# One DMA transpose per attention head instead of two, and a one-operation sine product in the rotation

### Which function is being tuned?

```python
def _rope(x, cos, sin):
    xr, xi = (x[..., 0::2], x[..., 1::2])
    c, s = (cos[None, None], sin[None, None])
    out = jnp.stack([xr * c - xi * s, xr * s + xi * c], axis=-1)
    return out.reshape(x.shape)
...
q = _layernorm(q, q_norm_w, q_norm_b)
k = _layernorm(k, k_norm_w, k_norm_b)
q = _rope(q, cos, sin)
k = _rope(k, cos, sin)
k = jnp.repeat(k, rep, axis=1)
v = jnp.repeat(v, rep, axis=1)
scores = jnp.einsum('bhqd,bhkd->bhqk', q, k) / math.sqrt(D)
causal = jnp.tril(jnp.ones((S, S), bool))
scores = jnp.where(causal[None, None], scores, -jnp.inf)
attn = jax.nn.softmax(scores, axis=-1)
out = jnp.einsum('bhqk,bhkd->bhqd', attn, v)
```

### What was edited?

The high and the low half of a head's probabilities are laid side by side in one row of 2 x keys columns, where before each half had a fixed place of 1024 columns. One DMA transpose, issued when the low half is there, turns the whole row, where before each half had its own, issued when that half was there. The values' matmuls read the low half from block i + 1 on. In the rotation, the sine product is one VectorE operation over 512 columns that reads the two 64-column parts of each head in reversed order, where before it was two operations of 256 columns.

```diff
-        ph = ph_words.bitcast(F16).rearrange("p (b v n) -> p b v n", b=2, v=2)
+        ph = ph_words.bitcast(F16).rearrange("p (b n) -> p b n", b=2)
...
-        PT = PT_words.bitcast(F16).rearrange("p (b v j t) -> p b v j t", b=3, v=2, j=NT)
+        PT = PT_words.bitcast(F16).rearrange("p (b j t) -> p b j t", b=3, j=2 * NT)
...
-        early_halves = [ph[:, b, v, 0:512] for b in range(2) for v in range(2)]
+        early_halves = [ph[:, b, v * T:v * T + 512] for b in range(2) for v in range(2)]
...
         def p_landed(eng, n):
-            eng.wait_ge(p_turned[n % 3], 32 * (n // 3 + 1))
+            eng.wait_ge(p_turned[n % 3], 16 * (n // 3 + 1))
...
-                for v, ready in enumerate((p_hi, p_lo)):
-                    sp.wait_ge(ready, n + 1)
-                    sp.dma_start_transpose(PT[:, b, v, 0:i + 1, :], ph[:, n % 2, v, 0:keys(n)]).then_inc(p_turned[b], 16)
+                sp.wait_ge(p_lo, n + 1)
+                sp.dma_start_transpose(PT[:, b, 0:2 * (i + 1), :], ph[:, n % 2, 0:2 * keys(n)]).then_inc(p_turned[b], 16)
...
-                        last = mm(ps, v[:, j, a, g * DH:(g + 1) * DH], PT[:, n % 3, b, j, :],
+                        last = mm(ps, v[:, j, a, g * DH:(g + 1) * DH], PT[:, n % 3, b * (i + 1) + j, :],
...
-                ac(ph[:, n % 2, 0, 0:keys(n)], pr[:, n % 2, 0:keys(n)], ACT.Copy,
+                ac(ph[:, n % 2, 0:keys(n)], pr[:, n % 2, 0:keys(n)], ACT.Copy,
...
-                stt(ph[:, n % 2, 1, 0:keys(n)], pr[:, n % 2, 0:keys(n)], rinv[:, n % 4:n % 4 + 1],
-                    ph[:, n % 2, 0, 0:keys(n)], ALU.mult, ALU.subtract).then_inc(p_lo, 1)
+                stt(ph[:, n % 2, keys(n):2 * keys(n)], pr[:, n % 2, 0:keys(n)], rinv[:, n % 4:n % 4 + 1],
+                    ph[:, n % 2, 0:keys(n)], ALU.mult, ALU.subtract).then_inc(p_lo, 1)
...
-                    tt(t2[:, :, 0:64], by_head(ps)[:, :, 64:128], table(rope_S[:, qk, 0:64]), ALU.mult)
-                    tt(t2[:, :, 64:128], by_head(ps)[:, :, 0:64], table(rope_S[:, qk, 64:128]),
-                       ALU.mult).then_inc(is_drained(job), 1)
+                    tt(t2.rearrange("p h (r d) -> p h r d", r=2), by_head(ps).rearrange("p h (r d) -> p h r d", r=2)[:, :, ::-1, :],
+                       table(rope_S[:, qk, :]).rearrange("p h (r d) -> p h r d", r=2), ALU.mult).then_inc(is_drained(job), 1)
```

### What did one profiled run look like?

One profiled execution on the slowest core, in us unless ns is written; L12 is line 12 of the kernel. 1 busy time (PEld: TensorE's weight loads), 2 busy tenths in 40 slices (PEclk: granted clock), 3 DMA queues, 4 the chain that ended last, 5 costly groups with the idle time before them and its releaser, 6 DMA issues.

```text
span 826.6 us, 14996 instructions
## 1 busy us (share of the span) xinstructions
PE 685.2 (83%) x5108; PEld 489.1 (59%) x5108; DVE 592.0 (72%) x1266; ACT 437.8 (53%) x1187; POOL 310.4 (38%) x403
## 2 busy tenths in 40 slices
PE   4998998687964656857988988998989999999984
PEld 4546665547921435634755755765766676677663
DVE  4367798345745777566877877988888898897643
ACT  1472222114423656666567477577667677757611
POOL 3002676240066634543743642633633553230000
PEclk9897999687996787998998999999999999999997
DMA  9200340433536232223334454556565676768700
GB/s 349 93 0 0 104 178 1 125 115 118 168 103 185 42 81 69 60 58 67 74 81 82 84 100 85 96 114 100 110 113 116 122 116 143 123 123 141 147 7 7
DMA packets 223020, 82.69 MB, mean 100 GB/s; under 512 B 201217, under 2 KB 217701, under 8 KB 222944
## 3 DMA queue, kind: packets, MB, share of 16 engines
q1 hardware_dynamic: 221024, 78.63, 41.7%
q0 software_dynamic: 768, 2.06, 0.8%
q10 hardware_dynamic: 1152, 1.05, 0.4%
HBM read 29.30 MB, written 4.19 MB: 41 GB/s over the span
## 4 chain that ended last, share of the span: by engine, by line
PE 19%; DVE 16%; SPq 8%; DMA 8%; issue 6%; ACT 5%; POOL 4%; DVEq 0%; ACTq 0%; POOLq 0%
PE psum L631 19%; DMA arena<-arena 8%; SPq L592 5%; SPq L601 3%; DVE arena L1533 3%; DVE arena L1542 2%; ACT arena L1108 1%; POOL arena L1801 1%; ACT arena L1119 1%; DVE arena L1598 1%; DVE arena L1640 1%; DVE arena L1587 1%; DVE arena L1588 1%; POOL dtb L1826 1%; DVE arena L1586 1%
## 5 line engine op out<-in xcount | busy, mean ns | idle before, releaser
L631 PE MATMUL psum<-arena 128*128 128x128 f16 (+6 forms) x4600 | 630.9, 297 | 99.5 <-DMA arena<-arena 56.8
L631 PEld LDWEIGHTS psum<-arena 128*128 128x128 f16 (+1 forms) x4600 | 428.1, 125 | 271.8 <-issue 98.0
L1119 ACT ACTIVATE arena<-arena 128x128 f16<-128x128 f32 (+7 forms) x128 | 99.5, 777 | 142.2 <-DVE arena L1538 105.0
L1542 DVE SCALAR_TENSOR_TENSOR arena<-arena 128x128 f16<-128x128 f32 (+7 forms) x128 | 114.0, 891 | 50.0 <-ACT arena L1119 49.0
L1533 DVE TENSOR_REDUCE arena<-psum 128x1 f32<-128x128 f32 (+7 forms) x128 | 95.3, 745 | 14.8 <-PE psum L631 14.4
L1108 ACT ACTIVATE arena<-psum,arena 128x128 f32<-128x128 f32 (+7 forms) x128 | 93.9, 733 | 8.0 <-DVE arena L1533 7.9
L1164 ACT ACTIVATE arena<-psum 128x128 f32<-128x128 f32 x160 | 41.6, 276 | 9.5 <-PE psum L631 9.5
L1699 POOL TENSOR_TENSOR arena<-arena,half_neg 128x4 f32<-128x4 f32 x40 | 42.9, 1072 | 3.3
L1697 POOL TENSOR_SCALAR ln_t<-ln_mv 128x1 f32<-128x1 f32 x32 | 6.1, 190 | 101.3 <-DVE ln_mv L1245 99.7
L1821 POOL TENSOR_TENSOR arena<-arena 128x512 f32<-128x512 f32 x24 | 38.4, 1599 | 14.3 <-DVE arena L1588 14.0
L1826 POOL TENSOR_TENSOR dtb<-arena,route 128x512 f16<-128x512 f32 x21 | 24.4, 1163 | 51.1 <-ACT route L1172 51.1
(11 more groups left out here) (195 smaller groups left out, 852.0 us busy)
## 6 DMA issues: line engine op xcount, KB each, us to landing
arena<-in_W SPq DMA_DIRECT2D x16, 352.0 KB, 7.8
arena<-in_wqkv SPq DMA_DIRECT2D x20, 256.0 KB, 2.7
arena<-arena SPq DMA_TRANSPOSE x262, 2.5
arena<-in_wmod SPq DMA_DIRECT2D x2, 1536.0 KB, 12.2
arena<-in_W SPq DMA_DIRECT2D x8, 256.0 KB, 3.5
arena<-in_wo SPq DMA_DIRECT2D x1, 2048.0 KB, 8.8
arena<-in_W_in SPq DMA_DIRECT2D x1, 1156.0 KB, 11.8
x<-in_x SPq DMA_DIRECT2D x1, 1024.0 KB, 6.0
```

Source lines behind the costliest of these rows:

```text
L631: return nc.tensor.matmul(out, lhsT=lhsT, rhs=rhs, start=start, stop=stop)
L1119: ac(ph[:, n % 2, 0, 0:keys(n)], pr[:, n % 2, 0:keys(n)], ACT.Copy, scale=rinv[:, n % 4:n % 4 + 1]).then_inc(p_hi, 1)
L1542: stt(ph[:, n % 2, 1, 0:keys(n)], pr[:, n % 2, 0:keys(n)], rinv[:, n % 4:n % 4 + 1], ph[:, n % 2, 0, 0:keys(n)], ALU.mult, ALU.subtract).t ...
```

### What were the times without the change?

| | |
|---|---|
| median of 3 runs | 825.4 us |
| profiled execution, own time | 828.53 us |
| its span | 826.6 us |
| TensorE / VectorE / ScalarE / GpSimd busy | 83% / 72% / 53% / 38% of the span |

### Did it help?

The edit saved 2.5% of the run time.

| | before | after |
|---|---|---|
| median | 825.06 us (4 runs) | 805.85 us (4 runs, 803.14 to 808.75) |
| profiled execution's span | 826.6 us | 804.4 us |
| mean granted clock of TensorE | 0.924 | 0.936 |
| issues of probability transposes | 256 | 128 |

The ratio of after to before is 0.9747, with a 95% interval of 0.9698 to 0.9797: 2.5% faster, about 20 us.

What follows compares the result with a forecast made beforehand. The prediction saw attention bound by the path from ScalarE and VectorE through SyncE's queue and DMA to TensorE. Its terms, -20 + 8 - 2 = -14 us, softened to -12 us, gave 813 us, range 800 to 831.

Steps and rivals of the forecast that it cites:

- the queue's term: SyncE's queue in attention: 128 fewer transpose issues, half of the chain's 41 us of issue time let go, -20 us.
- the bound in the path: Attention, about 270 to 790 us: probabilities pass ScalarE, VectorE, SyncE's queue, DMA, TensorE; no engine full early.
- the 41 us of issue time on the chain of waits: Probability transposes at L592: issuing them takes 5% of the span on the chain that ended last.
- The second term: Transposes: high half no longer travels while VectorE makes the low one; some 40 later landings, about 8 us more.
- softened to -12: Sum of -14 us cut to -12 us because ScalarE and VectorE still wait for each other.
- The landings: Probability transposes: double the columns land 0.2 us later at the small end, 0.5 us for the largest.
- the forecast 2 us: Rotation on VectorE: one sine product at 686 ns saves 6 us over 40 times, about 2 us counting.
- The way to a slower kernel: SyncE's queue: issue cost follows columns, nothing saved, high half loses its head start; 845 us, chance of slower 0.16.

### Why was the prediction right in direction and range, and too small in the queue's term?

The main cause of the 2.5%: SyncE's queue was nearly full of issues in the attention, each holding it for about 1.24 us, and in the first query tiles TensorE and ScalarE waited for the transposes in it; the change removes 128 of the issues. The runs show it in both directions. With one transpose per head as the only change the kernel took 0.9767 of the time before. With one spare, useless transpose issued per head behind the real one, the changed kernel went from 805.85 us to 834.86 us, or from 0.9747 to 1.0104 of the kernel before, while the real transposes landed after 3.0 us at the median in both. The queue's own idle time from 270 to 400 us says the same: 23.4 us before, 65.4 us after, 16.9 us with the spare issue.

- Where the time goes: the prediction saw the bound in the path from ScalarE over VectorE and SyncE's queue to TensorE, and that holds. TensorE's wait on the probability transposes fell from 44.9 to 23.3 us and ScalarE's from 36.9 to 17.5 us.
- The step that failed is a size, the queue's term. It was put at -20 us, by letting half of the 41 us of issue time on the chain of waits go. The runs put it higher in two ways. With both halves turned after the low half, two issues per head took 845.36 us and one took 805.85 us: by the ratios to the kernel before, 1.0205 - 0.9747 = 0.0458 of 825 us, about 38 us, which holds also what a head's own second issue puts off. With the spare issue, which puts off only what stands behind it, 1.0104 - 0.9747 = 0.0357, about 29 us. The likely reason is that the share of the chain does not hold what a full queue does to the transposes behind: those of q and k, and the next head's, start late too. The issues of q and k went from 3% to 1% of the chain, though their number stayed the same.
- The queue's idle time alone would not have sized it. It was as low from 550 to 700 us, 26.3 us of 150, where little came back. Of TensorE's 44.9 us of waiting for these transposes 29.0 us lay before 400 us, and there the gain is.
- The second term, the lost head start of the high half, was put at +8 us, as later landings alone, some 40 of 0.2 us, a number taken from no row. The term's size stays open. Of the kernels with as many issues as before in which both halves wait for the low one, the one with two issues for the head's own halves is 2.05% slower than the kernel before, about 17 us, and the one with the merged transpose and a spare issue 1.04%, about 9 us; both have the shorter sine product too.
- The terms add up to the measured change either way, -37.8 + 16.9 or -29.5 + 8.6 = -20.9 us, but they must, since each pair leads from the kernel before to the changed one by way of the same third kernel. The prediction had -20 + 8 - 2 = -14 us, softened to -12; measured are some 20. By the first pair of terms, two misses of opposite sign brought the forecast that near, and that is luck; by the second, only the queue's term is off by much.
- The landings: 0.2 us more was expected for double the columns, and 0.5 us for the largest. At the small end there was none (2.3 us at the median in both, 270 to 400 us); at the large end, from 700 us on, it was 0.9 us (2.8 to 3.7 us). The change gave nothing in the last two query tiles, which took 71.9 and 62.7 us before and 71.9 and 63.4 us after. The later landing is not shown to be the reason: the spare issue cost only 0.8 and 0.6 us in these tiles, and TensorE's wait there was short before, too.
- The sine product was priced right as an operation, 681 ns against 686 ns forecast. On the time it gave 0.16% alone, with an interval from -0.36% to +0.05%, so the forecast 2 us can be neither shown nor ruled out.
- The way to a slower kernel, that an issue's cost follows its columns, did not come about: 1.314 us at the median for twice the columns, against 1.236. It holds a little at the large end, 1.598 against 1.256 us.
- The forecast was softened because ScalarE and VectorE wait for each other. That wait is there: ScalarE waited for the reciprocal on VectorE 105.0 us before and 106.2 us after. No run shows what it costs. It did not keep the gain small; the gain was larger than forecast.

TensorE's granted clock rose with the gain, from 0.95 to 1.00 from 400 to 500 us, where 1.00 is the higher of its two levels, 2.4 GHz, throughout. It does not explain the gain, which is there at an equal mean clock: with one transpose per head as the only change one execution at 0.928 took 809.89 us, and the five executions of the kernel before at 0.928 to 0.930 took 826.56 to 830.28 us.

The Trainium skill, "DMA: Bandwidth & Descriptors", section "Rules for kernel authors", advises to coalesce many small transfers, since under 64 KB one pays mostly overhead. The trace agrees on the overhead: in the first tiles twice the bytes land in the same 2.3 us. A profit shows further up too: the third query tile, where each half was 96 KB, went from 61.0 to 54.7 us.

### What carries over to other kernels?

When a DMA queue's issues appear in the chain of waits, sum two things in each stretch: the queue's own idle time, and the waits of other engines that end in its transfers. Here the queue waited for work in less than a fifth of the time from 270 to 700 us; where TensorE also waited long for its transposes, an issue saved was worth more than its share of the chain, and where TensorE was 93% busy (600 to 700 us) and hardly waited, it was worth nothing. Merge transfers in a stretch of the first kind, even at the price of a head start for one half. In this kernel the profit came in the first tiles, where transfers are small and steps short; in the last tile, with rows of 512 KB, the merged transfer landed 0.9 us later and nothing was gained.

### What was not expected of the hardware?

The issue of a DMA transpose held SyncE's queue for about the same time at a 128 x 128 block (1.231 us) and at the whole row of both halves from 270 to 400 us, 64 to 192 KB (1.191 us). From there the median of the merged issue rose to 1.428 us from 550 to 700 us and 1.598 us from 700 us on, at rows of 512 KB. Those rows' landing grew by 0.9 us for some 256 KB more, an estimate of some 290 GB/s for the part that grows with size. The Trainium skill, "DMA: Bandwidth & Descriptors", section "Latency and other measured facts", gives DMA transposes an effective bandwidth of 261 GB/s with a non-contiguous middle dimension and about 350 to 400 GB/s when contiguous. The estimate for the growing part lies between the two; a whole row, 512 KB in the 3.7 us from issue to landing, comes to some 140 GB/s by the same kind of estimate.
